# Attention values from whole 32-bit exponents in some of the steps, in place of a high and a low part

## The edit

In the steps listed in `WHOLE_STEPS`, `FIRST_WHOLE_STEPS` and `LAST_WHOLE_STEPS`, TensorE makes one 32-bit matmul for every 128 queries, of the whole exponents by 32-bit latents and a column of ones (65 columns), where it made three 16-bit ones. It waits for the exponents instead of their low part, and neither VectorE nor GpSimd forms the low part of these steps. ScalarE writes a 32-bit copy of the latents once for each of the four sequences, and GpSimd fills two more columns of ones at the start.

```diff
-FILLS = 19
+FILLS = 21
...
+WHOLE_STEPS = {0: (4, 6, 8), 1: (10, 12), 2: (10, 12, 14), 3: (2, 4, 6), 4: (10, 12, 14), 5: (12, 14)}
+FIRST_WHOLE_STEPS = {r: (10, 12) for r in (1, 2, 3, 4)}
+LAST_WHOLE_STEPS = (2, 6, 10, 11, 12, 13, 14, 15)
+
+
+def whole_steps(g):
+
+    epoch, r = divmod(g, PAIRS)
+    if g == LAST:
+        return LAST_WHOLE_STEPS
+    return (WHOLE_STEPS if epoch else FIRST_WHOLE_STEPS).get(r, ())
...
-    return LATE_DVE_STEPS.get(g, DVE_STEPS)
+    return tuple(s for s in LATE_DVE_STEPS.get(g, DVE_STEPS) if s not in whole_steps(g))
...
-    return tuple(s for s in range(STEPS) if s not in dve_steps(g))
+    return tuple(s for s in range(STEPS) if s not in dve_steps(g) and s not in whole_steps(g))
...
+            cv_whole = [sb1(f"cv_whole{b}", [P, TILES, DH + 1]) for b in range(2)]
...
             def values(g, s, i, first):
-                t = s % STEPS
+                t, of = s % STEPS, g if s >= 0 else g - 1
                 h, kp = t // 8, t % 4
-                pool, done = low_parts_done(g if s >= 0 else g - 1, t)
+                whole = t in whole_steps(of)
...
-                    pe.wait_ge(lo_pool if pool else lo_dve, done)
+                    if whole:
+                        pe.wait_ge(probs_done, of * KEY_TILES + (2 * t + 2))
+                    else:
+                        pool, done = low_parts_done(of, t)
+                        pe.wait_ge(lo_pool if pool else lo_dve, done)
...
+                    if whole:
+                        mm = pe.matmul(acc[:, 0:DH + 1], probs[t % 4][:, i, q * P:(q + 1) * P],
+                                       cv_whole[batch_of(of) % 2][:, 2 * kp + i, :], start=opens, stop=kp == 3 and i == 1,
+                                       skip_group_check=True)
+                        continue
...
+                act.activation(cv_whole[b % 2][:, :, 0:DH], src.rearrange("p (t d) -> p t d", d=DH), ACT.Copy)
                 act.activation(cv[b % 2][:, :, 0:DH], src.rearrange("p (t d) -> p t d", d=DH), ACT.Copy).then_inc(cv_hi_done, 1)
...
+            fills += [(cv_whole[b][:, :, DH:DH + 1], 1.0) for b in range(2)]
```

## The computation

```python
q = apply_rope(split_heads(c_q @ w_up_q.T))
k = apply_rope(split_heads(c_kv @ w_up_k.T))
v = split_heads(c_kv @ w_up_v.T)
scores = jnp.einsum('bhqd,bhkd->bhqk', q, k) / 8
attn = jax.nn.softmax(scores, axis=-1)
out = jnp.einsum('bhqk,bhkd->bhqd', attn, v)
out = merge_heads(out) @ w_out.T + residual
```

## Baseline

| what | before |
|---|---|
| time, median of 3 runs | 1469.62 us (1464.49 to 1470.23) |
| profiled execution, its time | 1466.02 us |
| profiled execution, its span | 1463.9 us |
| TensorE busy | 1382.1 us (94%) |
| VectorE busy | 1199.9 us (82%) |
| ScalarE busy | 1043.5 us (71%) |
| GpSimd busy | 1128.9 us (77%) |
| share of the chain that ended last: TensorE / VectorE / ScalarE / GpSimd | 79% / 10% / 4% / 3% |

### One profiled run, no edit

One profiled execution on the slowest core, in us unless ns is written; L12 is line 12 of the kernel. 1 busy time (PEld: TensorE's weight loads), 2 busy tenths in 40 slices (PEclk: granted clock), 3 DMA queues, 4 the chain that ended last, 5 costly groups with the idle time before them and its releaser, 6 DMA issues.

```text
span 1463.9 us, 44926 instructions
## 1 busy us (share of the span) xinstructions
PE 1382.1 (94%) x17744; PEld 920.5 (63%) x17744; DVE 1199.9 (82%) x2693; ACT 1043.5 (71%) x2034; POOL 1128.9 (77%) x651
## 2 busy tenths in 40 slices
PE   3899999999999999999999998999999999989995
PEld 1366666666666665666666655666665656679994
DVE  7798887888888888978888898888888889874576
ACT  2777777778877876778777866777777867744444
POOL 5688887878787787879877877889887979716375
PEclk8999999999999999999999999999999999999997
DMA  6534544533333332433233223333333325144222
GB/s 180 125 108 142 145 145 114 172 122 93 74 92 92 81 81 74 112 84 82 73 93 83 72 66 89 85 85 85 85 81 95 85 70 170 34 101 111 72 59 76
DMA packets 112510, 142.28 MB, mean 97 GB/s; under 512 B 33328, under 2 KB 59952, under 8 KB 111920
## 3 DMA queue, kind: packets, MB, share of 16 engines
q1 hardware_dynamic: 109232, 133.14, 34.3%
q0 software_dynamic: 3072, 6.30, 1.5%
HBM read 16.42 MB, written 24.38 MB: 28 GB/s over the span
## 4 chain that ended last, share of the span: by engine, by line
PE 79%; DVE 10%; ACT 4%; POOL 3%; issue 3%; DMA 1%; SPq 0%; DVEq 0%; ACTq 0%; POOLq 0%
PE psum L872 13%; PE psum L980 12%; PE psum L978 12%; PE psum L999 7%; PE psum L1003 7%; PE psum L1001 7%; PE psum L1071 5%; DVE probs_lo L1584 4%; PE psum L1098 3%; PE psum L856 3%; PE psum L898 3%; PE psum L889 2%; DVE scan_out L1548 2%; POOL probs_lo L2019 1%; ACT ahead L1236 1%
## 5 line engine op out<-in xcount | busy, mean ns | idle before, releaser
L1248 ACT ACTIVATE probs<-psum 128x512 f32<-128x512 f32 x1024 | 618.4, 607 | 239.4 <-PE psum L980 238.8
L2019 POOL TENSOR_TENSOR probs_lo<-probs 128x1024 f16<-128x1024 f32 x295 | 639.0, 2171 | 169.9 <-ACT probs L1248 166.2
L999 PE MATMUL psum<-cv,probs 128*128 128x66 f16 x4096 | 475.7, 192 | 5.2 <-DVE probs_lo L1584 3.6
L1001 PE MATMUL psum<-cv,probs 128*128 128x64 f16 x4096 | 475.3, 193 | 0.0
L1003 PE MATMUL psum<-cv,probs_lo 128*128 128x66 f16 x4096 | 474.1, 192 | 0.0
L1548 DVE CUSTOM_DVE_ANT_0 scan_out<-psum,ahead 128x512 f16<-128x512 f32 x512 | 347.5, 686 | 134.0 <-PE psum L872 118.1
L1001 PEld LDWEIGHTS psum<-cv,probs 128*128 128x128 bf16 x4096 | 380.0, 97 | 109.9 <-issue 2.3
L999 PEld LDWEIGHTS psum<-cv,probs 128*128 128x128 bf16 x4096 | 385.1, 97 | 66.3 <-DVE probs_lo L1584 5.7
L978 PE MATMUL psum<-q_both,k_twice 128*128 128x512 f16 x1024 | 388.1, 379 | 3.3 <-ACT probs L1248 3.2
L980 PE MATMUL psum<-q_max,k_ones 65*128 65x512 f16 x1024 | 390.4, 381 | 0.0
L1003 PEld LDWEIGHTS psum<-cv,probs_lo 128*128 128x128 f16 x4096 | 379.7, 98 | 0.0
(11 more groups left out here) (220 smaller groups left out, 1722.1 us busy)
## 6 DMA issues: line engine op xcount, KB each, us to landing
t_swapped<-t_sin SPq DMA_DIRECT2D x248, 128.0 KB, 2.0
k_twice<-qk_hi SPq DMA_DIRECT2D x128, 128.0 KB
slots<-oacc SPq DMA_DIRECT2D x25, 512.0 KB, 3.1
q_lone<-qk_hi SPq DMA_DIRECT2D x64, 128.0 KB, 2.3
q_both<-qk_hi SPq DMA_DIRECT2D x64, 128.0 KB
q_both<-qk_lo SPq DMA_DIRECT2D x64, 128.0 KB
q_max<-qk_hi SPq DMA_DIRECT2D x64, 128.0 KB
k_ones<-qk_lo SPq DMA_DIRECT2D x64, 128.0 KB
```

What stands on the lines that cost most here:

```text
L999: pe.matmul(acc, high[:, q * P:(q + 1) * P, 1], v[:, 0:VLO], start=opens, stop=False, skip_group_check=True)
L1001: pe.matmul(acc[:, 0:DH], high[:, q * P:(q + 1) * P, 1], v[:, VLO:VW], start=False, stop=False, skip_group_check=True)
L1248: act.activation(probs[s % 4][:, i, :], score_ps[tile % SCORE_BANKS], ACT.Exp, scale=SCALE).then_inc(probs_done, 1)
L2019: pool.tensor_tensor(probs_lo[s % 4][:].rearrange("p a n -> p (a n)"), p, p.bitcast(BF16).rearrange("p (n two) -> p n two", two=2)[:, :, 1 ...
```

## Forecast, written ahead of the run

The prediction took TensorE to bound the attention. From 1469.6 us it added 63 us for 64 whole steps and gave back 18 us of stalls, making 1515 us, range 1495 to 1532.

## Timing with the edit

The edit cost 2.2% of the run time.

| what | before | after |
|---|---|---|
| time, median of 10 runs each | 1464.18 us | 1497.97 us |
| ratio after / before, 95% interval | | 1.0222 (1.0193 to 1.0251) |
| profiled execution, span | 1463.9 us | 1494.7 us |
| TensorE busy | 1382.1 us | 1433.6 us |
| VectorE busy | 1199.9 us | 1099.5 us |

A forecast was written before the change was run, and what follows sets the result against it.

The forecast's parts named there:

- TensorE as the bound: In the attention, TensorE sets the pace: 1196.3 of 1228.8 us busy, against VectorE 1052 us and GpSimd 1009 us.
- The cost of a whole step: In the attention, each whole step adds about 1.0 us to TensorE (1.73 against 0.74 us), 63 us in all.
- The count, 64 steps: By the diff's lists, 64 of 512 attention steps lose their low part, 8 of them in the last group.
- What is given back: Attention stalls caused by low parts, directly or by holding up VectorE's scans: 18 us of 50 given back.
- slack of 50 us: TensorE's true slack in the attention, taken as up to 50 us because matmuls' modelled tails hide short stalls; 32.5 us shows idle.
- The last group: At 1265 to 1298 us, TensorE is 4.2 us idle; eight whole steps remove these stalls but cost 8 us.
- The way to the other side: Attention stalls longer than shown: all 50 us and 20 us of shared waits go, giving 1463 us; chance of faster 0.07.

## Looking back

### Why the prediction was right

The kernel was forecast to go from 1469.6 to 1515 us, by 45 us, with a range of 1495 to 1532. It went by 32.5 us to 1498 us: the right way and within the range, near its lower end. Of the 17 us between 1515 and 1498, 5 us are the kernel before, whose median was 1469.6 us over 3 runs and 1464.2 us over 10; the rest is in the terms below.

The main cause: a step whose exponents go whole into TensorE as 32-bit weights holds that engine for 1.68 us, where the three 16-bit matmuls in place of each one held it for 0.74 us, and TensorE sets the pace of the attention. With only the matmuls changed, and all the other engines' work kept, the kernel took 55.3 us more (ratio 1.0377, interval 50.4 to 60.3 us). The low parts that the other engines no longer form give back less than half of that: with only these left out, and the 16-bit matmuls kept, the kernel took 24.5 us less (ratio 0.9833, interval 19.6 to 29.2 us).

- TensorE as the bound: right. Its share of the chain that ended last rose from 79% to 85%.
- The cost of a whole step was taken from eight 32-bit matmuls of 64 columns that the kernel had already, 1.73 us for the eight, and put at 1.0 us more than a step of three 16-bit matmuls (8 x 0.09 is 0.72 us, but the 0.74 us used is what such a step holds). It measured 0.94 us: 60 us for 64 steps where 63 were forecast. With the low parts kept, the time shows 55.3 us of these 60. Some 4 us fell into idle time that TensorE had anyway (its visible idle time in the attention was 29.6 us there and 34.0 us before), and up to 5.5 us of the 55.3 us, an estimate from the granted clocks of 0.981 and 0.984, are a lower clock and not work.
- The count, 64 steps, is the trace's: 1024 records at 16 a step.
- What is given back was the mis-sized term: 18 us of a slack of 50 us were forecast, and it is 23 to 28 us. With only the low parts left out the kernel took 24.5 us less; 55.3 - 32.5 leaves 22.8 us, 60 - 32.5 leaves 27.5 us. I had put it so low because a group showed about 1 us of idle time, less than the 2 to 3 us that its whole steps cost. That held for the first group of each of the last three batches, but not for the fifth: in the second batch the fifth group took 40.8 us before and 40.8 us after, so its three whole steps cost nothing in the end, and 38.0 us with the low parts left out alone. The idle rows do show most of it: TensorE's visible idle time fell from 29.9 to 13.3 us up to the last group and from 4.1 us to nothing in it, 20.7 us together. The rest can lie under the modelled tails of matmuls or in the clock, which granted 0.987 in the median after and 0.984 before (at most 4 us, an estimate); no run separates them. The 50 us of slack in all are shown by no run.
- The last group: whole steps were said to remove its stalls of 4 us and cost 8 us. It went from 25.9 to 30.2 us, 4.3 us more, where 8 - 4 makes 4: right. With only the last group's eight steps put back it took 25.8 us.
- The way to the other side, 1463 us, needed 70 us of stalls to go. With all 64 low parts gone and no price paid at all the kernel still took 1445 us, 24.5 us less, so there were no more than some 25 us to win (29 us by the end of the interval).

### What to carry to other kernels

Before an operand goes whole into a matmul that was split, look in the trace for a matmul of that type and weight size, and take the distance between starts: here one 32-bit matmul cost 0.21 us and the three 16-bit ones it replaced 0.09 us together. Work moved onto the engine that sets the pace is paid nearly in full wherever that engine wasn't waiting; take it only where the trace shows it waiting for the very work that goes, and take no more steps than the wait is long. And a group that looks slow in one profile may have been slow in that execution alone: look at the granted clock before building on it.

### What the hardware showed that was not expected

The price of a 32-bit matmul didn't depend on its columns: with 8, 64 and 65 columns a record took 0.105 to 0.108 us from start to start.

The granted clock falls inside the attention after TensorE has waited, and the wait then costs twice. Windows of the kernel with whole matmuls and all low parts still formed, in its last group (columns as in the windows above: width, busy us of TensorE, its weight loads, VectorE, ScalarE and GpSimd, granted clock, DMA share, GB/s):

```profile
1328.00:1332.00 4.00, 4.00 (x65) 2.66 (x64) 4.00 (x6) 4.00 (x9) 3.39 (x3) 1.00 0.10 33
1332.00:1336.00 4.00, 1.98 (x32) 1.25 (x29) 3.97 (x4) 2.55 (x6) 3.81 (x3) 1.00 0.07 20
1336.00:1340.00 4.00, 4.00 (x28) 2.88 (x28) 3.94 (x10) 0.82 (x2) 0.43 (x1) 0.63 0.08 24
1340.00:1344.00 4.00, 4.00 (x77) 3.02 (x75) 2.28 (x4) 2.55 (x5) 1.51 (x1) 0.94 0.41 93
```

TensorE is busy for 1.98 of 4 us, VectorE for 3.97, and in the next 4 us the clock is at 0.63 of 2.4 GHz, a mean over 2.4 and 1.2 GHz. In the chain of waits of the same stretch, the 16 records of the next whole step take 2.41 us and the score matmul behind them 0.43 us, where the kernel after has 1.73 and 0.22 us in its own last group:

```profile
1335.63 2.41 PE psum L1015 x16
1338.04 0.43 PE psum L992
```

```profile
1300.71 0.22 PE psum L994
1300.93 1.73 PE psum L1018 x16
```

Between 60 us and the end of the attention the profiled execution of before has two such falls (at 899 and 1182 us), that of after one (at 632 us), and the one with the low parts kept five (at 640, 722, 903, 1231 and 1337 us). In these traces TensorE had stood still for 1.6 to 2.9 us in a row shortly before each of them. Fewer waits went with fewer falls, but they also shift from one execution to the next, and no run isolates them. The Trainium skill, TensorE: Matmul & The Clock Gate, section What's actually happening, says of the clock that it has these two levels and falls when the engine has been idle. The trace agrees on the levels; before the fall shown here the engine wasn't idle throughout, but busy for 1.98 of 4 us.

The clock also misled a forecast. With whole steps in the fifth and sixth groups of the last three batches only, 15 of the 64, the kernel was expected to take 1 to 5 us less than the kernel before, and it took 4.4 us more (ratio 1.003). The sixth group of the third batch took 42.0 us before and 38.2 us after, and one of the two falls of before stands in it (884.5 to 926.5 us). I had read its 3.9 us as a gain of the change. In the sixth groups without a fall there is no gain: that of the second batch took 37.1 us before, 38.8 with all 64 whole steps and 38.1 with the 15 of the fifth and sixth groups; that of the fourth 35.5, 36.5 and 37.0 us. In the run with these 15 steps whole and no others, a fall at 1171 us stands in the fifth group of the fourth batch, which took 44.9 us there against 40.9 us with all 64 steps.
